# Layer 1's layer norm as one pipeline of chunks, and image 1's projection, residual sum and statistics inside the last two row slots of image 0

## What was changed

Image 1's loads of the projection's inputs are issued by ScalarE's queue at the end of image 0, into buffers that lie over `neg` and `vb`; its projection matmuls stand between the value matmuls of the last two slots, and its sums with x and statistics at the end of VectorE's last two slots. The group norm is applied in halves. The layer norm's stages are issued chunk by chunk in one software pipeline: mean and variance use the two halves of `ps_o`, q and v the two halves of `ps_s`; the root is a function of ScalarE with one correction step on VectorE for each chunk (instead of the trip through DRAM and the power on GpSimd), and the bias moves from VectorE to ScalarE. The fitting of the weights moves behind image 0's fourth chunk. Semaphore names and the lines that only delete the old loops are left out below.

```diff
@@ -1039,7 +1039,7 @@
         NG = KT // GR
-        PRO = 8 * 3 + 16
+        PRO = NCH + 2 * NCH
         USE = PRO + RB * NQ
@@ -1070,10 +1070,10 @@
         mhalf = sb("mhalf1", [P, KT])
-        tv = sb("tv", [P, KT])
-        ty = sb("ty", [P, KT])
-        tt = sb("tt", [P, KT])
+        eps2 = sb("eps2", [CP, 1])
         neg = sb("neg", [P, NQ, QB])
+        o_buf = neg[0:CP, :, :].rearrange("p s (t n) -> p s t n", t=CT)
+        x_buf = vb[0:CP, :].rearrange("p (s t n) -> p s t n", s=4, t=CT)
         nbias = sb("nbias", [P, 2, NQ])
@@ -1098,12 +1098,12 @@
             xg = sb("xg", [CP, CT, N], F32, first)
-            o_buf = sb("o_buf", [CP, 4, CT, CH], F32, first)
-            x_buf = sb("x_buf", [CP, 4, CT, CH], F32, first)
+            below_sq = sb("below_sq", [CP, 8, CT, CH], F32, first)
             sq_buf = sb("sq_buf", [CP, 2, CT, CH], F32, first)
...
         with ExitStack() as second:
+            below_xs = sb("below_xs", [CP, CT, 2 * CH], F32, second)
             xs = sb("xs", [CP, 2, 2, CT, CH], F16, second)
@@ -1186,12 +1186,10 @@
                 def image(b):
-                    if b:
-                        sp.wait_ge(w_done, NG * RB * b)
-                    for c in range(NCH):
+                    for c in range(NCH if b == 0 else 0):
                         s = c % 4
                         if c >= 4:
-                            sp.wait_ge(stat, (STAT + NCH) * b + c - 3)
+                            sp.wait_ge(stat, c - 3)
                         cols = slice(c * CH, (c + 1) * CH)
@@ -1200,15 +1198,6 @@
                         sp.dma_start(res_dram[b, :, cols].rearrange("(t p) n -> p t n", p=CP), xg[:, :, cols]).then_inc(res_out, 16)
-                    sp.wait_ge(s_free, b * PRO + 2 + 24)
-                    sp.dma_start(m_dram, vb[0:1, :]).then_inc(v_out, 16)
-                    sp.wait_ge(v_out, 16 * b + 16)
-                    sp.dma_start(tv[:, :], m_dram.rearrange("o (p t) -> (o p) t", p=P)).then_inc(v_in, 16)
-                    sp.wait_ge(tok, TOK * b + 4)
-                    sp.dma_start(r_dram.rearrange("o (p t) -> (o p) t", p=P), ty[:, :]).then_inc(r_out, 16)
-                    sp.wait_ge(r_out, 16 * b + 16)
-                    sp.dma_start(rn[0:CP, :], r_dram.partition_broadcast(CP)).then_inc(r_in, 16)
                     sp.wait_ge(res_out, 16 * NCH * (b + 1))
@@ -1298,20 +1287,19 @@
                 pool.memset(spread[:, :], 1.0)
+                pool.memset(eps2[:, :], 2e-5)
                 pool.memset(mhalf[:, :], -0.5).then_inc(powed, 1)
...
                 for b in range(B):
-                    pool.wait_ge(pow_asked, 2 * b + 2)
+                    pool.wait_ge(pow_asked, b + 2)
                     pool.tensor_tensor(gst[:, 3, :], gst[:, 2, :], mhalf[0:CP, 0:CT], ALU.pow).then_inc(powed, 1)
-                    pool.wait_ge(g_made, CT * b + CT)
                     for c in range(NCH):
+                        pool.wait_ge(g_made, 2 * CT * b + CT * (1 + c // 4))
                         cols = slice(c * CH, (c + 1) * CH)
                         pool.tensor_tensor(xg[:, :, cols], xg[:, :, cols], g[:, :, cols], ALU.add).then_inc(xg_made, 1)
-                    pool.wait_ge(pow_asked, 2 * b + 3)
-                    pool.tensor_tensor(ty[:, :], tv[:, :], mhalf[:, :], ALU.pow).then_inc(powed, 1)
                     for c in range(NCH):
@@ -1350,36 +1338,59 @@
                 for b in range(B):
-                    for c in range(NCH):
+                    def square_dev(c):
                         act.wait_ge(dev_made, NCH * b + c + 1)
                         if c >= 2:
-                            act.wait_ge(s_full, b * USE + 16 + c - 1)
+                            act.wait_ge(var_full, NCH * b + c - 1)
                         act.activation(sq_buf[:, c % 2, :, :], g[:, :, c * CH:(c + 1) * CH], ACT.Square).then_inc(sq_made, 1)
...
+                    def first_root(c):
+                        cols = slice(c * CH, (c + 1) * CH)
+                        act.wait_ge(var_full, NCH * b + c + 1)
+                        act.activation(rn[0:CP, cols], ps_o[0:CP, CH:2 * CH], ACT.Abs_reciprocal_sqrt, bias=eps2[:, 0:1],
+                                       scale=2.0).then_inc(root_made, 1)
+                    def bias_x(c):
+                        cols = slice(c * CH, (c + 1) * CH)
+                        for t in range(CT):
+                            act.wait_ge(ln_op, CT * (NCH * b + c) + t + 1)
+                            act.activation(g[:, t, cols], g[:, t, cols], ACT.Identity, bias=pvec[:, t, 2:3]).then_inc(x_done, 1)
                     def high_x(c):
-                        act.wait_ge(ln_op, LN * b + 4 * c + 4)
+                        cols = slice(c * CH, (c + 1) * CH)
+                        act.wait_ge(x_done, CT * (NCH * b + c) + CT)
                         if c >= 2:
                             act.wait_ge(k_in[c % 2], 6 * 16 * (NCH // 2 * b + c // 2))
-                        act.activation(xs[:, c % 2, 0, :, :], g[:, :, c * CH:(c + 1) * CH], ACT.Copy).then_inc(xh_made, 1)
-                    def high_qv(c):
-                        u = 24 + 2 * c
+                        act.activation(xs[:, c % 2, 0, :, :], g[:, :, cols], ACT.Copy).then_inc(xh_made, 1)
+                    def high_q(c):
+                        u = NCH + 2 * c
                         act.wait_ge(s_full, b * USE + u + 1)
...
                                        ACT.Copy).then_inc(ph_made, 1)
-                        u += 1
+                    def high_v(c):
+                        u = NCH + 2 * c + 1
                         act.wait_ge(s_full, b * USE + u + 1)
...
-                    for c in range(NCH):
-                        high_x(c)
-                        if c >= 2:
-                            high_qv(c - 2)
-                    high_qv(NCH - 2)
-                    high_qv(NCH - 1)
+                    square_dev(0)
+                    for i in range(NCH + 2):
+                        if i >= 2:
+                            high_v(i - 2)
+                        if i < NCH:
+                            first_root(i)
+                            bias_x(i)
+                        if 1 <= i <= NCH:
+                            high_q(i - 1)
+                        if i + 1 < NCH:
+                            square_dev(i + 1)
+                        if i < NCH:
+                            high_x(i)
@@ -1460,6 +1471,20 @@
+                    if b + 1 < B:
+                        for c in range(NQ):
+                            act.wait_ge(relued[c], RB * (b + 1))
+                            act.wait_ge(exped[c], RB * (b + 1))
+                            act.wait_ge(p_made[c], RB * (b + 1) - 1)
+                        for c in range(NCH):
+                            s = c % 4
+                            if c >= 4:
+                                act.wait_ge(stat, (STAT + NCH) * (b + 1) + c - 3)
+                            cols = slice(c * CH, (c + 1) * CH)
+                            for buf, src in ((o_buf, o_dram[b + 1]), (x_buf, x[b + 1])):
+                                act.dma_start(buf[:, s, :, :],
+                                              src[:, cols].rearrange("(t p) n -> p t n", p=CP)).then_inc(chunk_in[s], 16)
             @block.tensor
@@ -1470,30 +1495,17 @@
-                for b in range(B):
-                    n = [0]
...
-                    if not b:
+                def project(b, c):
+                    s = c % 4
+                    pe.wait_ge(chunk_in[s], 32 * (2 * b + c // 4 + 1))
+                    pe.wait_ge(s_free, b * PRO + c + 1)
+                    for o in range(CT):
+                        for t in range(CT):
+                            ins = pe.matmul(ps_s[0:CP, c % 2, o * CH:(o + 1) * CH], wp[:, t, o * CP:(o + 1) * CP],
+                                            o_buf[:, s, t, :], start=(t == 0), stop=(t == CT - 1))
+                    ins.then_inc(s_full, 1)
+                    if not b and c == 2:
                         pe.wait_ge(reach_op, REACH)
@@ -1508,29 +1520,43 @@
+                for b in range(B):
+                    n = [NCH]
+                    def pair_free():
+                        n[0] += 1
+                        pe.wait_ge(s_free, b * PRO + n[0])
+                        return (n[0] - 1) % 2
+                    if not b:
+                        for c in range(NCH):
+                            project(b, c)
                     for j, src in enumerate((0, 2)):
...
-                    pe.wait_ge(g_made, CT * b + CT)
-                    for c in range(NCH):
-                        i = pair_free()
+                    def mean_of(c):
+                        pe.wait_ge(g_made, 2 * CT * b + CT * (1 + c // 4))
+                        if c:
+                            pe.wait_ge(dev_made, NCH * b + c)
                         for t in range(CT):
-                            ins = pe.matmul(ps_s[0:CP, i, 0:CH], meanm[:, :], g[:, t, c * CH:(c + 1) * CH],
```

(179 more changed lines are left out.)

13 lines of the change are left out of this document (removed).

## The computation

```python
def _L1_conv_ref(x, ln_w, ln_b, Wq, Wk, Wv, w1, w2):        # x: (2, 192, 64, 64), n = 4096 tokens
    xf = x.reshape(b, c, h * w).transpose(0, 2, 1)
    mu = jnp.mean(xf, axis=-1, keepdims=True)
    var = jnp.mean(jnp.square(xf - mu), axis=-1, keepdims=True)
    xn = (xf - mu) * jax.lax.rsqrt(var + EPS) * ln_w + ln_b
    Q, K, V = xn @ Wq.T, xn @ Wk.T, xn @ Wv.T                # written short
    S = jnp.einsum('bnd,bmd->bnm', Q, K)
    attn = e1 / denom * softmax(S) + e2 / denom * jnp.square(relu(S))
    out = jnp.einsum('bnm,bmd->bnd', attn, V)
    return out.transpose(0, 2, 1).reshape(b, c, h, w) + x

# _gn: group norm with 32 groups; _L0_conv_ref: 1x1 conv, depthwise 3x3, 4-head attention over all tokens, projection
x = x + _L0_conv_ref(_gn(x), ...)
x = x + _L1_conv_ref(_gn(x), ...)
```

## The kernel as it stood

| | us |
|---|---|
| median of three runs | 3435.48 |
| the profiled execution's own time | 3435.1 |
| its span | 3433.3 |
| PE / ACT / DVE / POOL busy over the span | 3195.7 / 2154.3 / 1903.7 / 982.9 |
| image 0: group norm applied from / first score matmul | 2000.54 / 2130.51 |
| image 0: last score tile read by VectorE / last value matmul ends | 2661.61 / 2693.62 |
| image 1: first projection matmul / group norm applied from | 2703.49 / 2741.23 |
| image 1: broadcast root has landed | 2799.05 |

### One profiled run, no edit

The page is one execution under the profiler, slowest core; times in us unless marked ns, Lnnn a source line. Parts: engine busy times, 40 slices in busy tenths (PEclk is TensorE's granted clock), DMA queues, the critical chain, the costliest instruction groups (busy, mean ns, idle before and its releaser), DMA issues. The chain is left out here.

```text
span 3433.3 us, 47850 instructions
## 1 busy us (share of the span) xinstructions
PE 3195.7 (93%) x16354; PEld 1272.3 (37%) x16354; DVE 1903.7 (55%) x2460; ACT 2154.3 (63%) x2368; POOL 982.9 (29%) x502
## 2 busy tenths in 40 slices
PE   4799999999999999999999768999999668999998
PEld 1222222222223222232222224555555334555554
DVE  6552347521563425455210255888888546888886
ACT  5356556565565665555666403888888126888886
POOL 1002021020030200110200021666666243666665
PEclk7899999999999999999999888999999889999999
DMA  5312122121131111310200233777777634777777
GB/s 152 87 29 61 45 43 62 45 46 51 38 76 50 25 45 45 73 49 10 63 10 5 57 91 91 132 142 144 144 144 142 127 99 100 144 143 143 143 143 133
DMA packets 688681, 289.44 MB, mean 84 GB/s; under 512 B 603218, under 2 KB 644946, under 8 KB 686482
## 3 DMA queue, kind: packets, MB, share of 16 engines
q1 hardware_dynamic: 687028, 285.19, 39.0%
q10 hardware_dynamic: 1472, 1.97, 0.2%
HBM read 89.17 MB, written 34.28 MB: 36 GB/s over the span
## 5 line engine op out<-in xcount | busy, mean ns | idle before, releaser
L437 ACT ACTIVATE prob<-ps_s,cur 128x1024 f32<-128x1024 f32 x1024 | 1085.0, 1110 | 722.8 <-PE ps_s L652 721.7
L665 PE MATMUL ps_a<-prob,vt 128*64 128x512 f32 x4096 | 993.3, 606 | 0.0
L1334 POOL TENSOR_TENSOR p_lo<-gp,p_hi 128x1024 f16<-128x1024 f32 x256 | 551.7, 2165 | 401.6 <-ACT p_hi L1433 396.5
L1561 PE MATMUL ps_s<-kst,qs 128*128 128x512 f16 x2560 | 638.9, 383 | 20.3 <-DMA qs<-q_scratch 12.0
L1574 PE MATMUL ps_o<-v_hl,at_hi 128*128 128x384 f16 x2048 | 545.7, 328 | 27.0 <-DMA at_lo<-p_lo 25.9
L646 PE MATMUL ps_s<-q_a,k_a 128*128 128x512 f16 x2048 | 534.8, 383 | 3.6 <-issue 1.6
L1574 PE MATMUL ps_o<-v_hl,at_lo 128*128 128x192 f16 x2048 | 504.0, 247 | 0.0
L665 PEld LDWEIGHTS ps_a<-prob,vt 128*64 128x64 f32 x4096 | 248.7, 136 | 409.7 <-issue 409.0
L1808 DVE TENSOR_SCALAR_CACHE_REDUCE neg<-ps_s,mix 128x1024 f32<-128x1024 f32 x256 | 327.4, 1279 | 128.3 <-PE ps_s L1561 126.7
L1561 PEld LDWEIGHTS ps_s<-kst,qs 128*128 128x128 f16 x2560 | 244.8, 99 | 246.8 <-issue 22.8
L646 PEld LDWEIGHTS ps_s<-q_a,k_a 128*128 128x128 f16 x2048 | 132.5, 97 | 542.9 <-ACT prob L437 473.3
(11 more groups left out here) (218 smaller groups left out, 2716.3 us busy)
## 6 DMA issues: line engine op xcount, KB each, us to landing
z<-z_scratch SPq DMA_DIRECT2D x80, 384.0 KB, 3.7
sq<-rn_scratch SPq DMA_DIRECT2D x14, 768.0 KB, 10.1
qs<-q_scratch SPq DMA_DIRECT2D x64, 128.0 KB, 2.8
rden<-den_scratch SPq DMA_DIRECT2D x64, 96.0 KB, 2.2
o_scratch<-o_s SPq DMA_DIRECT2D x64, 96.0 KB, 1.9
o_buf<-o_scratch SPq DMA_DIRECT2D x16, 384.0 KB, 4.4
x_buf<-in_x SPq DMA_DIRECT2D x16, 384.0 KB, 5.5
res_scratch<-xg SPq DMA_DIRECT2D x16, 384.0 KB, 3.0
```

What stands on the lines that cost most here:

```text
L437: act.activation(prob[:, a % PR, :], ps_s[:, a % 2, :], ACT.Exp, bias=cur[:, slot:slot + 1], scale=1.0 / SPLIT).then_inc(exped, 1)
L665: ins = pe.matmul(ps_a[h * HALF:(h + 1) * HALF, j % 2, :], vt[:, slot, m, :], prob[:, a % PR, h * CH:(h + 1) * CH], start=(m == 0), stop=( ...
L1334: pool.tensor_tensor(p_lo[:, cols], prob[s][:, cols], p_hi[:, cols], ALU.subtract).then_inc(lo_made[c], 1)
L1561: ins = pe.matmul(ps_s[:, c % 2, h * CH:(h + 1) * CH], qs[:, s, qt, :], kst[:, ktile, cols], start=(t == 0), stop=(t == len(terms) - 1))
```

## Forecast, written ahead of the run

The prediction took TensorE to bound each stage of the layer norm pipeline, at 9.9 to 10.5 us per chunk. Gains of 30 + 28 + 15 us less 3 us made 70 us, giving 3366 us, range 3350 to 3388.

## Timing with the edit

New time over old: 0.9969, so close to no change.

The changed kernel takes 3426.52 us (median of 9 runs, 3423.19 to 3429.18) against 3436.65 us for the kernel before (median of 9 runs taken beside it). The ratio is 0.9969, with a 95% interval of 0.996 to 0.9977: 10 us faster, where 70 us were forecast. The profiled execution of the changed kernel spans 3427.3 us, the one of before 3433.3 us; the profiled execution is the slowest of the changed kernel's nine, so the two traces are 6 us apart and not 10.

What follows compares the result with a forecast made beforehand.

Steps and rivals of the forecast that it cites:

- A gain of 70 us: Whole kernel: 30 and 28 us from the norms, 15 from the last two slots, less 3 for the fit.
- 100 us for each image: Group norm to first score: 9 us opening, 82 us chunks, 9 us to the score, instead of 130.0 for image 0.
- 82 us for the eight chunks: Layer norm pipeline: TensorE bounds each stage at 9.9 to 10.5 us per chunk, VectorE about 7, ScalarE 6.
- 9 us for the first chunk: Opening of the layer norm pipeline: first mean, deviation, square and variance take 9 us.
- The 9 us from the last q to the first score: End of the layer norm stretch: last q to first score takes 9 us, as before the change.
- 30 + 28 us for the two images: Group norm to first score: the pipeline saves 30 us for image 0 and 28 us for image 1.
- 3 us for fitting the weights: Image 0's projection: fitting the weights between two chunks, with its matmuls, costs back some 3 us.
- 15 us from the last two slots: End of image 0: image 1's projection in the last slots starts its group norm at 2726 instead of 2741.2 us.
- The feared way to a slower kernel: Chunk stages don't overlap, 17 to 18 us each, and projections fully delay value matmuls: 3450 us; chance of slower 0.02.

Runs made afterwards that it cites:

- The three removed costs: Changed kernel with late weights fit, q's store ahead of k's placing, GpSimd sums for 8 of 512 columns: together 3380.11 us; singly 3421.16, 3406.6 and 3416.67 us.
- two of the single edits: Against the changed kernel, separately: store of q ahead of placing of k, 3406.6 us; GpSimd's sums for 8 of 512 columns, 3416.67 us.

## Review

### Why the prediction was wrong

The direction was right and the size was not: 3366 us (3350 to 3388) was forecast, 3426.52 us measured. A gain of 70 us was forecast (30 and 28 in the two images' norms, 15 in the last two slots of image 0, less 3 for the fit of the weights), and 10 us came.

**The main cause.** The forecast let the eight chunks of the layer norm pass at the pace of TensorE's own matmuls, 100 us for each image from the group norm to the first score. It took 120.7 and 120.9 us (130.0 and 124.2 before). Two couplings that the forecast left out account for nearly all of the difference. One is a ring through SyncE's queue of DMA issues, in which the order of the issues is as before the change: the store of q waits behind the placing of a later chunk's k, which waits for GpSimd, and ScalarE needs the stored buffer back before it can make the next square. With the two issues swapped and nothing else, the stretches took 110.6 and 110.3 us, and the kernel 3406.6 us. The other is GpSimd's eight sums of x and the group norm, which run beside the first chunk: VectorE's operations on two SBUF tensors take 2.1 to 2.7 us beside them and 0.69 us otherwise. With these sums cut to 8 of 512 columns the stretches took 111.5 and 112.3 us, and the kernel 3416.67 us.

**82 us for the eight chunks, at 9.9 to 10.5 us by TensorE.** From the end of the first variance to the end of the last q it took 96.6 us in image 0, the largest miss of the sum. The idea of the bound was right: a chunk takes 9.47 us where nothing but TensorE's matmuls holds it up. In the changed kernel the ring set the pace, 10.8 us from the fourth chunk on; with the store of q issued first the same piece took 88.6 us. The forecast summed each engine's work for a chunk (about 7 us on VectorE, 6 on ScalarE) and never followed a buffer from its writer to the queue that frees it.

**9 us for the first chunk, and the opening as a whole.** The first variance ended 13.2 us after the group norm began (2011.57 to 2024.77 us), and the second one, after 10.88 us in which TensorE was idle, at 2042.67. The forecast gave GpSimd's sums no term, neither as work nor as a hold on VectorE's other operations. The 9 us from the last q to the first score took 10.9 us, and 8.8 us with the store of q issued first. TensorE also ran these first groups of four matmuls at 3.73 us instead of 1.88: the granted clock was 0.59 between 2020 and 2040 us, with TensorE busy for 8.08 of the 20 us, so it ran at 1.2 GHz for most of that time.

**30 + 28 us for the two images.** Measured 9.3 and 3.3 us. A small part is in the start of the sum: image 1 was taken at about the 130 us of image 0 and stood at 124.2. With the two couplings and the misplaced fit taken out together (most of GpSimd's sums left out, so no finished kernel) the stretches took 102.6 and 101.8 us, which is the forecast's 100 us within 3%, and the kernel took 3380.11 us. In image 0 they were 12.6, 81.2 and 8.8 us where 9, 82 and 9 had been forecast, so the accounting of the pipeline was sound for a kernel without the couplings, but for the first chunk.

**3 us for fitting the weights between two chunks of image 0's projection.** Measured 9.3 us (37.2 to 46.5 us), which by itself gives back all that image 0's norm had gained. VectorE is needed after every chunk there and waited only 0.7 us for each of the second and third: the 5.7 us of the fit are in the chain that ended last in full, as are its 2.4 us of matmuls. TensorE, made to wait for 3.27 us, then took 10.36 us for two chunks, where a chunk had taken 3.45 us at 1980 us; the granted clock was 0.72 from 1995 to 2005 us, so TensorE ran at 1.2 GHz for a part of it. With the fit moved behind the first subtraction of the mean the stretch took 38.0 us and the next one 2.7 us more, and the kernel 3421.16 us.

**15 us from the last two slots.** Measured 7.1 us in the profile. That the projection waits for loads and delays value matmuls was foreseen, and the wait was 8.75 us. What was missed is what these loads and the last rows' transposes do to each other: the loads landed after 10.7 us at the median instead of 4.3 to 5.2, and transposes issued among them after 8.5 to 15.2 us instead of 3.1 to 4.7. With the projection put behind the slots again and only the loads left early, the last value matmul ended 37.8 us after the last row's factors instead of 26.8, and the kernel took 3434.62 us. So the matmuls in the slots brought 8 us, and the early load next to nothing. With x loaded for 8 of 512 columns the loads landed after 4.2 us, and the stretch fell by 3.0 us only. The Trainium skill (DMA: Bandwidth & Descriptors, section Issuing engines are not separate DMA queues) says that DMAs issued from several engines run on the same 16 DMA engines and interleave; by that rule, the trace agrees: the loads stand in ScalarE's queue and the transposes in SyncE's.

**The feared way to a slower kernel**, reloaded function tables in every stage, did not come about: ScalarE loaded a table for the root once for each image (1.28 us), ahead of the first variance, and kept it through its squares and copies. It loaded a second one in each image at the first exponential of the scores (1.28 us); the kernel before has neither load in layer 1.

What stays open: the changed kernel's profile also has 1.7 us more ahead of layer 1, 1.0 and 0.5 us more in the scores and 1.2 us more at the end, none of which an experiment addressed (the first of them lies within what the other traces show for the same code, 1963.7 to 1965.4 us); and whether the loads could be started soon enough to go below 64 us in the last slots was not tried.

### What to carry to other kernels

When passes are folded into one pipeline, add up each engine's work for a stage, and then also go round every ring of buffers, with the in-order DMA queue as an engine of its own: the store that frees a buffer must not be issued behind something that waits for the next stage. Look up what else runs on GpSimd in that stretch, since its sums here lengthened VectorE's operations on SBUF, and put one-off work where VectorE is idle, not merely where its data are ready. Work moved into idle slots of TensorE brings its loads along, and those meet the transfers that made the slots idle.

### What the runs showed that was not expected

- While GpSimd adds two SBUF tensors, VectorE's operations of 96 x 512 with two SBUF inputs took 2.12 to 2.73 us instead of 0.69 to 0.70; the one that reads its first input from PSUM stayed at 0.69 us. Two operations with one SBUF tensor, moved beside the sums with the fit, took 2.40 and 2.19 us instead of 0.31 and 0.17.
- Swapping two issues in SyncE's queue took 19.9 us off, twice what the whole change brought.
- While loads were issued on ScalarE's queue, the issue of a transpose on SyncE's queue took longer. In the changed kernel's timeline one took 1.23 us just ahead of the loads, and the next ones:

```profile
2679.01 1.23 SPq L1258 DMA_TRANSPOSE at_lo<-p_lo  x1
...
2683.36 8.20 SPq L1258 DMA_TRANSPOSE at_lo<-p_lo  x1
2691.65 4.67 SPq L1256 DMA_TRANSPOSE at_hi<-p_hi  x1
```

- The three removed costs gave more together (46.4 us) than one by one (35.2 us). The difference is that of the unedited last slots, which took 72.4 and 73.4 us in the profiles of two of the single edits and 64.6 us with all three; why they vary so is open.
